# Column scaling of the second layer's softmax P by its inverse sums: moved from GpSimd to ScalarE

## The edit

`norm2` is taken out of GpSimd's list and put into ScalarE's, as an activation of kind Copy with the inverse sum of each query as its scale. ScalarE's list for a group becomes exp 0, exp 1, norm 0, the high part of the previous group's output, exp 2, norm 1, exp 3, norm 2, norm 3, and then as before. TensorE's transposes and VectorE's inversion wait for ScalarE's semaphore in place of GpSimd's.

```diff
@@ gpsimd
-            def norm2(i, h):
-                e.wait_ge(ev("dv_inv2"), 4 * i + h + 1)
-                e.tensor_tensor(prob[:, h, :], prob[:, h, :], inv2[:, h:h + 1].broadcast_to([P, KEYS]), ALU.mult)\
-                    .then_inc(ev("po_norm"), 1)
...
             for i in range(GROUPS):
-                for h in range(R2):
-                    norm2(i, h)
                 if i + 1 < GROUPS:
                     cached_kT_low(i + 1)
@@ vector
             def inverse2(i, h):
                 e.wait_ge(ev("ac_exp2"), 4 * i + h + 1)
-                since(e, "po_norm", 4 * i + h - 3)
+                since(e, "ac_norm", 4 * i + h - 3)
@@ scalar
+            def norm2(i, h):
+                e.wait_ge(ev("dv_inv2"), 4 * i + h + 1)
+                e.activation(prob[:, h, :], prob[:, h, :], ACT.Copy, scale=inv2[:, h:h + 1]).then_inc(ev("ac_norm"), 1)
...
                 exp2(i, 0)
                 exp2(i, 1)
+                norm2(i, 0)
                 if prev:
                     o2_high(i - 1)
                 exp2(i, 2)
+                norm2(i, 1)
                 exp2(i, 3)
+                norm2(i, 2)
+                norm2(i, 3)
                 if nxt:
                     cached_kT_high(i + 1)
                     squares(i + 1)
@@ tensor, p2T
-                e.wait_ge(ev("po_norm"), 4 * (i + 1))
+                e.wait_ge(ev("ac_norm"), 4 * (i + 1))
```

## The program it belongs to

```python
q = _rope(_rmsnorm(x @ Wq.T, q_norm_w), pos)      # 32 heads x 128
k = _rope(_rmsnorm(x @ Wk.T, k_norm_w), pos)      # 8 heads x 128
v = x @ Wv.T
k_all = concat([kc, k], axis=1)                   # 512 cached + 128 new keys
v_all = concat([vc, v], axis=1)
scores = einsum('bqhd,bkhd->bhqk', q, k_all) * SCALE
scores = where(valid, scores, -1e+30)
probs = softmax(scores, axis=-1)
o = einsum('bhqk,bkhd->bqhd', probs, v_all)
out = einsum('bse,de->bsd', o, Wo)
```

## Baseline

| | before |
|---|---|
| time, median of 3 runs | 1397.86 us (1397.32 to 1400.35) |
| the profiled execution: its own time, its span | 1399.05 us, 1397.3 us |
| PE busy | 1314.3 us (94%) |
| ACT busy | 897.4 us (64%) |
| DVE busy | 896.1 us (64%) |
| POOL busy | 922.4 us (66%) |
| stretch 790.00 to 807.70 us: PE / ACT / POOL busy, of 17.70 us | 17.70 / 11.39 / 12.53 us |
| chain of waits that ended last: PE's share | 88% |

### Profiler output for the unedited kernel

The page is one execution under the profiler, slowest core; times in us unless marked ns, Lnnn a source line. Parts: engine busy times, 40 slices in busy tenths (PEclk is TensorE's granted clock), DMA queues, the critical chain, the costliest instruction groups (busy, mean ns, idle before and its releaser), DMA issues.

```text
span 1397.3 us, 28813 instructions
## 1 busy us (share of the span) xinstructions
PE 1314.3 (94%) x7824; PEld 1132.4 (81%) x7824; DVE 896.1 (64%) x2399; ACT 897.4 (64%) x2709; POOL 922.4 (66%) x1075
## 2 busy tenths in 40 slices
PE   4587986799999999999999999999999999999998
PEld 3466764688888888888888888888888888888876
DVE  5355665466666666666666666666666666667742
ACT  3367787466666666666666666666666666666631
POOL 1594614478678777877787777677877787767710
PEclk9899998999999999999999999999999999999999
DMA  6856855244224522442343234423432442232113
GB/s 213 194 153 182 209 138 144 58 133 129 70 66 131 136 66 78 130 113 63 93 130 100 61 95 128 112 68 89 137 96 63 121 134 67 63 70 63 45 35 104
DMA packets 244481, 149.51 MB, mean 107 GB/s; under 512 B 159962, under 2 KB 206426, under 8 KB 243298
## 3 DMA queue, kind: packets, MB, share of 16 engines
q1 hardware_dynamic: 239714, 130.90, 36.5%
q0 software_dynamic: 4608, 16.78, 3.6%
HBM read 118.22 MB, written 29.36 MB: 106 GB/s over the span
## 4 chain that ended last, share of the span: by engine, by line
PE 88%; DMA 3%; POOL 2%; ACT 2%; issue 1%; DVE 1%; SPq 1%; ACTq 0%; DVEq 0%; POOLq 0%
PE bank L1506 7%; PE pair L1494 6%; PE pair L1496 5%; PE pair L1495 5%; PE bank L1519 5%; PE bank L1521 5%; PE bank L1520 5%; PE pair L1314 5%; PE pair L1315 5%; PE pair L1316 5%; PE bank L1451 4%; PE bank L1453 4%; PE bank L1452 4%; PE pair L1506 3%; PE bank L1315 2%; PE bank L1316 2%
## 5 line engine op out<-in xcount | busy, mean ns | idle before, releaser
L660 POOL TENSOR_TENSOR prob<-prob,stats 128x640 f32<-128x640 f32 x256 | 315.9, 1256 | 76.0 <-DVE stats L897 75.9
L1179 ACT ACTIVATE prob<-prob,stats 128x640 f32<-128x640 f32 x256 | 213.1, 832 | 88.8 <-DVE stats L888 85.5
L888 DVE CUSTOM_DVE_ANT_0 prob<-pair,key_mask,stats 128x640 f32<-128x640 f32 x256 | 226.2, 884 | 59.1 <-PE pair L1496 54.0
L649 POOL TENSOR_TENSOR V_l<-kv,V_h 128x512 fp32r<-128x512 f32 x64 | 82.9, 1296 | 134.5 <-ACT V_h L1167 134.5
L1494 PE MATMUL pair<-KT_h,QT_h 128*128 128x320 f32 x512 | 164.8, 322 | 3.0 <-POOL KT_l L655 3.0
L902 DVE TENSOR_TENSOR PT_l<-bank,PT_h 128x512 fp32r<-128x512 f32 x214 | 144.7, 685 | 28.8 <-ACT PT_h L1186 28.8
L1496 PE MATMUL pair<-KT_h,QT_l 128*128 128x320 f32 x512 | 159.3, 311 | 0.0
L1495 PE MATMUL pair<-KT_l,QT_h 128*128 128x320 f32 x512 | 159.2, 311 | 0.0
L1186 ACT ACTIVATE PT_h<-bank 128x512 fp32r<-128x512 f32 x214 | 127.5, 599 | 42.4 <-PE bank L1506 42.4
L854 DVE TENSOR_TENSOR qk<-bank,tabs 128x512 f32<-128x512 f32 x64 | 44.2, 691 | 126.1 <-ACT sq_junk L1128 126.1
L1506 PE MATMUL bank<-ident,prob 128*128 128x128 f32 x856 | 124.7, 272 | 0.0
(11 more groups left out here) (214 smaller groups left out, 3817.8 us busy)
## 6 DMA issues: line engine op xcount, KB each, us to landing
tabs<-tabs_dram SPq DMA_DIRECT2D x64, 256.0 KB, 3.8
kv<-rows_dram SPq DMA_DIRECT2D x64, 256.0 KB, 4.9
kv<-in_v_cache SPq DMA_DIRECT2D x1024, 16.0 KB
rows_dram<-rows_in SPq DMA_DIRECT2D x28, 512.0 KB, 3.4
wst<-in_w_qkv SPq DMA_DIRECT2D x32, 384.0 KB, 4.4
wost<-in_w_o SPq DMA_DIRECT2D x32, 256.0 KB, 3.1
lw_raw<-in_lora_w SPq DMA_DIRECT2D x7, 1024.0 KB, 7.5
qst<-qk_dram SPq DMA_DIRECT2D x48, 128.0 KB, 4.4
```

Of the source, the lines that this page charges most:

```text
L660: e.tensor_tensor(prob[:, h, :], prob[:, h, :], inv2[:, h:h + 1].broadcast_to([P, KEYS]), ALU.mult)\
L888: e.tensor_tensor_reduce(out=prob[:, h, :].rearrange("p (a k) -> p a k", a=2), in0=pair[h % 2][:, :, 0:KEYS // 2], in1=key_mask[:, b, :].r ...
L1179: e.activation(prob[:, h, :], prob[:, h, :], ACT.Exp, bias=nm2[:, h:h + 1], scale=-1.0, accum_out=sum2[:, h:h + 1]).then_inc(ev("ac_exp2"), 1)
```

## Timing with the edit

Run time went up by 5.5%.

With the scaling on ScalarE the kernel took 1474.15 us (median of 4 runs, 1472.37 to 1474.42) against 1397.59 us before: 1.0546 times the time, 95% interval 1.0525 to 1.0567. That is 76.6 us, or 1.2 us in each of 63 groups. The forecast was 1527 us, with a range of 1485 to 1565 us. The granted TensorE clock was 0.978 to 0.981 in the changed kernel's runs and 0.975 to 0.979 in those of the kernel before, so the clock has no part in the loss.

The account below looks back on a forecast made before the run. The prediction took TensorE to be the bound in the second layer. Its three stalls, 0.95, 0.7 and 0.4 us, sum to 2.05 us in each of 63 groups, 129 us, giving 1527 us, range 1485 to 1565.

Parts of the forecast that it names:

- GpSimd's relief buys nothing by itself: Second layer: TensorE never idles between 790 and 807.7 us, so the change acts only through when TensorE's operands come.
- The fourth scaling ends at about 815.5: ScalarE's list in one group: four copies of 0.75 us, 3 us together, end there; GpSimd had ended scaling at 814.39.
- First stall: TensorE, free for the transposes of P at 814.60, waits about 0.95 us for the scaling in each group.
- Second stall: Later squares and rope shift the transpose of Q by 1.65 us, 0.7 us of it beyond the first stall.
- the forecast's own moments, 819.85 and 818.26: 819.85: forecast end of GpSimd's sum, before at 817.26; 818.26: where the transpose of Q stood before the change.
- Third stall: Key scaling moves from 819.16 to 821.8, ahead of P's low parts on VectorE; products with V lose another 0.4 us.
- The range covers copies of 0.65 to 0.85 us: Basis of the 1485 to 1565 us range: that copy length on ScalarE, and a third stall of nothing to 0.9 us.
- Not slower only if the copies take about 0.35 us each: Case where ScalarE's list fits the slack of the transposes: about 1398 us; chances 0.02 faster, 0.02 within 0.2%.

## Looking back

### Why the forecast had the direction and missed the size

The main cause of the loss is that ScalarE's list in each group became 2.4 us longer ahead of the next group's sums of squares. These had waited 0.5 us for TensorE's projection before, and now started 1.8 us later. From them a chain runs over VectorE's rope and GpSimd's sum to TensorE's transposes of the next Q, which had 0.85 us of slack: they came 0.95 us late, and the next group's first scores 1.2 us late. Shown: with GpSimd scaling P in time, and three copies for nothing ahead of the squares on ScalarE, the kernel took 1479.9 us, the whole loss (82 us; the changed kernel lost 77 us, and had its rope 0.06 us earlier). So the loss needs neither P scaled on ScalarE nor P late.

- "TensorE is the bound, and GpSimd's relief buys nothing by itself." Right. GpSimd's busy time fell from 922 to 608 us, and a kernel in which it stayed at 930 us and only ScalarE's list was lengthened lost as much and more (1489.4 us).
- "The fourth scaling ends at about 815.5." This step failed. The high part of the cached K stood at 812.30, so the forecast made ScalarE's list 3.2 us longer, more than the 3 us of the four copies. It became 2.44 us longer: the cached K starts 8.70 us behind the first scores, where it was 6.26 us. That is four copies of 0.72 us from start to start, 2.88 us, less 0.44 us of waits inside the old list that the copies filled and the forecast did not give back. The prediction does not write out the terms of 815.5. A sum that comes to 815.48 takes 0.97 us for each exponential, the distance of the first two starts in the kernel before, 0.75 us for each copy and 0.55 us for the output's high part, from the first exponential at 808.05; and the 0.97 us held a wait for VectorE's maximum. Measured, the four exponential steps take 0.88, 0.83, 0.82 and 0.81 us, together 0.54 us less than that sum has; the copies 0.12 us less, and the output's high part, at 0.47 us, 0.08 us less. The lines that should have been read, of the kernel before (timeline of ScalarE), and below them the packed list of the changed kernel:

```profile
808.05 0.83 ACT L1179 ACTIVATE prob<-prob,stats 128x640 f32<-128x640 f32 x1 [1.11 <-DVE stats L888]
809.02 0.83 ACT L1179 ACTIVATE prob<-prob,stats 128x640 f32<-128x640 f32 x1
...
811.47 0.83 ACT L1179 ACTIVATE prob<-prob,stats 128x640 f32<-128x640 f32 x1
812.30 0.61 ACT L1152 ACTIVATE KT_h<-kv 128x512 fp32r<-128x512 f32 x1
```

```profile
864.82 0.83 ACT L1172 ACTIVATE prob<-prob,stats 128x640 f32<-128x640 f32 x1
865.65 0.82 ACT L1177 ACTIVATE prob<-prob,stats 128x640 f32<-128x640 f32 x1
866.37 0.57 ACT L1188 ACTIVATE OT_h<-bank 128x512 fp32r<-128x512 f32 x1
866.84 0.82 ACT L1172 ACTIVATE prob<-prob,stats 128x640 f32<-128x640 f32 x1
867.56 0.19 ACT L1172 ACTIVATION_READ_ACCUMULATOR prob<-prob,stats 128x1 f32 x1
867.66 0.82 ACT L1177 ACTIVATE prob<-prob,stats 128x640 f32<-128x640 f32 x1
```

  The last exponential and what follows it in the kernel before start 0.83 us apart, because nothing waits there. That was the step to take, and the first two starts, 0.97 us apart, were not.
- "First stall, at the transposes of P: 0.95 us." It was 0.29 us, mainly by the error above. Nor is it a term of its own here: with P made late by GpSimd alone the kernel before went from 1396 to 1431 us, and with the squares already late the same delay of P changed nothing (1480.0 against 1479.9 us). TensorE does the transposes of P ahead of those of Q, so what it waits at the first it need not wait at the second, and here only the later end counts.
- "Second stall, at the transposes of Q, 0.7 us beyond the first." The mechanism is the main one. That it was 0.66 us, so near to 0.7, is luck, as both ends of that difference were too late by as much. In total those transposes moved by 0.95 us and not by 1.65 us: the rope came 1.80 us late where the forecast had 2.55 us. The slack was mis-sized too, and the other way: 1.0 us was counted from the end of GpSimd's sum, but transposes that wait for the sum start 0.15 us behind its end, which leaves 0.85 us. The two lines of the changed kernel:

```profile
873.66 1.29 POOL L628 TENSOR_TENSOR qk<-qk,qk_sin 128x512 f32<-128x512 f32 x1 [1.05 <-DVE qk_sin L849]
...
875.10 0.63 PE L1469 MATMUL pair<-ident,qk 128*128 128x128 f32 x4 [0.43 <-POOL qk L628]
```

  And the forecast's own moments, 819.85 and 818.26, are 1.59 us apart and not 1.65. Moving the cached K's high part (0.52 us) behind the squares, and its low part later in GpSimd's list, with all scalings left on ScalarE, brought the kernel to 1443.3 us.
- "Third stall, from the late key scaling: 0.4 us." The mechanism is borne out by the trace, the size was 0.25 us. With half of the heads on ScalarE both transposes were in time, the key scaling was 0.8 us late, and the kernel lost 12 us, of which a group 0.14 us longer explains 9. That this stall goes away when VectorE's order is changed was not tried.
- "The range covers copies of 0.65 to 0.85 us." The range was drawn around the copies, which were nearly right, and not around the steps of the exponentials between them, which carried most of the error. It does not hold its own low ends together either: copies of 0.65 us and no third stall come to 1.25 us in each group by its sum, 1477 us. The measured time lies below that too. Sum: 0.29 + 0.66 + 0.25 = 1.20 us x 63 = 76 us, where 0.95 + 0.7 + 0.4 had given 129 us.
- "Not slower only if the copies take about 0.35 us each." The copies took 0.72 us from start to start, so this did not come up.

The Trainium skill, page "ScalarE: Activation LUTs", section "What ACT_TABLE_LOAD costs", says that an activation with an immediate scale and bias takes 186 ns and 0.833 ns per column, about 93 ns more for each of the two that is read from a 128x1 tile, and that activations back to back overlap by about 93 ns. Worked out from that page, the estimate for the scaling of 640 columns is 812 ns, and 719 ns from start to start. The trace agrees: 817 ns on the page of the profile, and 0.72 us between the starts at 865.65 and 866.37.

### What to carry to other kernels

Where work is added to an engine that is busy two thirds of the time, its busy share did not tell the price: two scalings cost 12 us here, and four cost 77 us. Look for what stands behind the added work in that engine's list, follow its chain to the engine that sets the time, and compare the delay with the slack at the far end. Take an engine's pace from starts with no wait between them, and where several delays meet ahead of one instruction, as P's and the chain's did here, count the latest and not their sum.

### What the runs showed of the hardware

An exponential with a running sum and a plain scaled copy of the same 128x640 tile are shown with nearly the same length (825 and 817 ns on the page), and yet the next instruction starts 0.81 to 0.83 us after the one and 0.72 us after the other. The exponential is followed by a record of 0.19 us that reads the sum out (867.56 above), and the copy is not. Copies that wait for the copy before them on the same engine lose the overlap: in the kernel with three idle copies they start at 872.63, 873.53 and 874.46, 0.90 and 0.93 us apart, and what follows the last of them without waiting for it starts 0.73 us behind it:

```profile
874.46 0.83 ACT L1187 ACTIVATE sq_junk<-ident 128x640 bf16<-128x640 f32 x1
875.19 0.61 ACT L1154 ACTIVATE KT_h<-kv 128x512 fp32r<-128x512 f32 x1
```

GpSimd's 128x640 multiplication took 1256 ns in the kernel before, and 1254 ns in the kernel where ScalarE had three more copies in each group.
